# Block items kept out of the last key/value and the query steps, and two more own-row buffers

## The chip, the cores and the metric

The kernel runs on the 8 cores of one Trainium2 chip. A core has a matrix engine (TensorE, PE in the rows, with its weight loads apart as PEld), VectorE (DVE), ScalarE (ACT), GpSimd (POOL) and SyncE (SP), each with an instruction stream of its own, and 16 DMA engines that move data between HBM and the core's SBUF. The metric is the device time in microseconds (us) of the slowest core.

## What is computed

The input x is two sequences of 8192 rows of 1024 numbers. Each row is normalised, and the result xn goes two ways, whose results are both added to x: linear attention with a small MLP behind it, and a gated MLP whose operands are rounded to a 4-bit grid in blocks of 16.

```python
xn = layernorm(x)
# way 1: n1 = rmsnorm(xn); q, k, v = n1 @ qkv_w.T, 16 heads of 64
q, k = exp(-0.5*q*q), exp(-0.5*k*k)
kv = einsum('bhnd,bhne->bhde', k, v)        # over all rows of a sequence
out = (q @ kv) / (q @ k.sum(rows) + 1e-6)
x1 = xn + gamma * (out @ proj_w.T + proj_b)
way1 = x1 + gamma * (gelu(rmsnorm(x1) @ conv1_w.T + b1) @ conv2_w.T + b2)
# way 2: Q rounds blocks of 16: scale = max|block|/6, then to 0, .5, 1, 1.5, 2, 3, 4, 6
h = silu(Q(xn) @ Q(w_gate).T) * (Q(xn) @ Q(w_up).T)      # 2816 wide
way2 = Q(h) @ Q(w_down).T
y = x + way1 + way2
```

## The kernel before

Four cores share a sequence. Every core makes keys and values for its whole sequence (64 tiles of 128 rows, T_all) and everything else for its own quarter (16 tiles, T_own). The program is a list of beats that make_plan writes, and all engines go through it in the same order:

- 64 **kv** beats, one tile each: key and value products (L1296), their squares and exponentials, and the sums over rows. DVE takes the statistics of the rows, two tiles at a time (L966, every second beat), ScalarE writes the normalised tile (L722), and SP loads x and the transposed tile.
- **fin**: DVE casts the sums into the bfloat16 weights kvbd and ksbd (L1088 and L1089, six of each).
- 8 **qn** beats: the query products of the first 512 own rows, on TensorE (L1329), the square and exponential (ScalarE, L782), the two small products with ksbd and kvbd (L1355 is the first), and the normalise on DVE (L1026 into phb).
- 16 **proj** beats, one own tile each, which the prediction calls output steps 0 to 15: projection, the residual add on DVE (add_x1), and the row norm that makes xn2: ScalarE squares and sums (L822), DVE scales (scale_xn2), a DMA stores xn2 to memory, from where it is later loaded transposed. POOL rebuilds xn from x (x_norm, L1198), adds (x_sum) and stores the sum. In the first eight, TensorE also does the remaining queries, two a step, and DVE their normalises. SP loads the rows of x (xo_load, into the buffers xo), and the transposed weight tiles of the gated MLP into a ring (ring_load).
- 44 **unit** beats (the products of gate and up, L1449) mixed with 16 **conv1** and 16 **conv2** beats (the other MLP, L1467 and L1478), then 16 **down** beats (L1496). Two engines fold scales into the conv weights first: c1_fold on ScalarE and c2_fold on POOL, which wait until the projection is through and the sums of all own tiles are stored.

Rounding a 128x1024 piece of data to the grid is one **item**, spread over this program: g, u and d are 128 rows of w_gate, w_up and w_down, x is an own tile, h a piece of the hidden rows. An item runs as: load by POOL's queue; scale half on DVE (L1000 maximum of each block, L1003, L1006 reciprocal, L1008 product); Abs on ScalarE one beat later (L795 into mag); round half on DVE (L1015 and L1018), two beats behind the scale half in kv beats and one later on; product with the scale on POOL (L1167), and store. POOL then loads the next item of the same slot. There are six slots (val0 to val5 in the rows below) until two beats before the last kv beat, and four after. Two more kinds have no DVE part: p is 128 rows of proj_w times gamma on POOL (L1176), w a query weight folded on ScalarE.

Where items go is set by credits in make_plan: each beat adds what it has to spare on DVE (cd) and POOL (cp), each item takes 6.0 from cd and 3.2 from cp, and as long as both suffice, up to three items from the list jobs go into the beat:

```python
room = 3
while jobs and room and kind != 'unit':
    k = jobs[0][0]
    if cd < dve.get(k, 0.0) or cp < pool[k]:
        break
```

Within a beat, jobs(b) on DVE comes behind the beat's other DVE work, and writes the scale half of a new item and the round half of an old one by turns. An engine takes its instructions in order.

The buffers xo0 to xo3 hold the own tiles 0 to 15 in turn: tile t is loaded at step t - 2, once the sum of tile t - 4 is stored.

Of the kernel before, what the change touches and what calls it, by code (L numbers as in the profile page):

```python
# [8 lines left out]
F32 = mybir.dt.float32  # L9
# [6 lines left out]
C = 1024  # L16
# [52 lines left out]
def make_plan(T_all, T_own):  # L69
# [34 lines left out]
    for b, (kind, a) in enumerate(beats):  # L104
# [8 lines left out]
        elif kind == 'fin':  # L113
            cd += 8.0
            cp += 12.0
        elif kind == 'qn':
            cd += 1.5
            cp += 2.0
        elif kind == 'proj':
            cd += 3.8 if a < T_own // 2 else 0.5  # L120
            cp += 2.4 if a < T_own // 2 else 0.0
        elif kind == 'unit':
            cd -= 1.0
            cp += 4.2
            items.append(Item('h', a, b))
        elif kind == 'conv1':
            cd += 6.0
            cp += 6.9
        elif kind == 'conv2':
            cd += 4.6  # L130
            cp += 5.0
        room = 3
        while jobs and room and kind != 'unit':
            k = jobs[0][0]
            if cd < dve.get(k, 0.0) or cp < pool[k]:
                break
# [11 lines left out]
def build_nc(S_batch, S_core):  # L148
# [114 lines left out]

    es = ExitStack()
# [18 lines left out]
    L_xo = sems('l_xo', 4)  # L283
    L_oa = sems('l_oa', 4)
# [151 lines left out]
    xo = [at(f'xo{i}', [128, C], F32, A0 + (96 + 4 * i) * KB) for i in range(4)]  # L436
# [65 lines left out]
    def sync_program(engine):  # L502
# [22 lines left out]
        def xo_load(t):  # L525
            if t >= 4:
                sp.wait_ge(L_oa[t % 4], 16 * (t // 4))
            else:
                sp.wait_ge(P_v, 2 * T_all)
            engine.dma_start(xo[t % 4][:],  # L530
                             d_x[OG0 * 512 + t * 128:OG0 * 512 + (t + 1) * 128, :]
                             ).then_inc(L_xo[t % 4], 16)
# [96 lines left out]
        for b, (kind, a) in enumerate(beats):  # L629
# [58 lines left out]
    def scalar_program(engine):  # L688
# [445 lines left out]
    def gpsimd_program(engine):  # L1134
# [54 lines left out]
        def x_norm(t):  # L1189
            gp.wait_ge(L_xo[t % 4], 16 * (t // 4 + 1))  # L1190
# [7 lines left out]
            engine.tensor_scalar(x1[t % 3][:], xo[t % 4][:], own_r[:, t:t + 1],  # L1198
                                 own_n[:, t:t + 1], ALU.mult, ALU.add).then_inc(G_n, 1)

        def x_sum(t):
            gp.wait_ge(V_x1, 2 * t + 2)
            gp.wait_ge(G_n, t + 1)
            engine.tensor_tensor(xo[t % 4][:], x1[t % 3][:], xo[t % 4][:], ALU.add
                                 ).then_inc(G_xo, 1)
            gp.wait_ge(G_xo, t + 1)
            engine.dma_start(d_oa[t * 128:(t + 1) * 128, :], xo[t % 4][:]
                             ).then_inc(L_oa[t % 4], 16)

        def c2_fold(f):  # L1210
            gp.wait_ge(P_pj, 2 * T_own)
            for k in range(4):
                gp.wait_ge(L_oa[k], 16 * (T_own // 4))
# [4 lines left out]
        def oat_load(t):  # L1218
            gp.wait_ge(L_oa[t % 4], 16 * (t // 4 + 1))
# [345 lines left out]
```

## Time and profile before

| What | Value |
|---|---|
| time, median of 3 runs | 1504.38 us (1502.89 to 1507.51) |
| profiled execution: span of the slowest core, core 4 | 1488.0 us |
| spans of the eight cores | 1476.3 to 1488.0 us |
| TensorE busy | 1347.6 us, 91% |
| DVE busy | 1063.1 us, 71% |
| ScalarE busy | 687.8 us, 46% |
| POOL busy | 547.6 us, 37% |
| chain that ended last, by engine | PE 40%, DVE 23%, issue 14%, DMA 14% |
| time of the output steps in the span | 605.6 to 735.8 us |

The span runs from the first to the last instruction of a core; what lies between it and a run's time is outside the profile. All times of rows are us from the start of core 4's span. A row of a timeline gives the start, the duration, engine, line, instruction, operands (out<-in), shape and how many of them follow one another; in square brackets stands how long the engine was idle before it and what ended that. The shares are averages over stages that differ: DVE is busy over 90% of much of the key/value stage and about 10% of the down stage.

### The profile page before, as it was taken

The numbers are of one execution on the slowest core, as the hardware profiler recorded it, in microseconds if no ns is written. First come the engines' busy times: TensorE is split into PE (matmuls) and PEld (weight loads), VectorE is DVE, ScalarE is ACT, GpSimd is POOL, SyncE is SP. The second block draws the span as 40 slices with busy tenths as digits, with TensorE's granted clock in tenths as the row PEclk, the third lists the DMA queues.
The fourth block names the chain that finished last, engine by engine and source line by source line (L and its number), as shares of the span: only waits on it lengthen the run. The fifth ranks groups of instructions, "written<-read, shape, count | busy, mean of one in ns | idle before, by whom it ended". The sixth has DMA issues, their size and how long they took to land.

```text
span 1488.0 us, 20700 instructions; the slowest of 8 cores (1476.3 to 1488.0 us)
## 1 busy us (share of the span) xinstructions
PE 1347.6 (91%) x6496; PEld 613.4 (41%) x6496; DVE 1063.1 (71%) x1256; ACT 687.8 (46%) x1017; POOL 547.6 (37%) x474
## 2 busy tenths in 40 slices
PE   2899999898999986898787869999999999999998
PEld 1344444443444432333233324444444456444433
DVE  4498999998999968698369998879788767111111
ACT  4578776565788845776352433235324421300000
POOL 3233444555333434458616573334333323100000
PEclk9899999999999997999899989999999999999999
DMA  9798889787553359468992635625534159895981
GB/s 296 217 235 235 238 228 225 228 235 211 160 142 100 114 175 232 111 186 205 224 288 86 169 100 117 146 85 107 99 100 121 36 106 177 187 199 128 183 174 71
DMA packets 273866, 248.38 MB, mean 167 GB/s; under 512 B 224848, under 2 KB 224864, under 8 KB 273760
## 3 DMA queue, kind: packets, MB, share of 16 engines
q1 hardware_dynamic: 234768, 113.85, 37.3%
q0 software_dynamic: 30928, 108.05, 22.5%
q10 hardware_dynamic: 8064, 25.17, 5.7%
q8 instruction: 54, 0.88, 0.3%
q14 instruction: 52, 0.43, 0.1%
HBM read 129.56 MB, written 64.49 MB: 130 GB/s over the span
## 4 chain that ended last, share of the span: by engine, by line
PE 40%; DVE 23%; issue 14%; DMA 14%; POOL 4%; SPq 2%; ACT 2%; DVEq 1%; ACTq 0%; POOLq 0%
PE ps L1449 15%; PE ps L1496 8%; PE ps L1478 7%; DVE val L1015 6%; PE ps L1467 5%; DVE scl L1000 5%; DVE scl L1003 3%; DVE bnb L966 3%; DMA val<-w_up 3%; DVE inv L1006 2%; PE ps L1329 2%; DMA val<-w_gate 2%; SPq L592 2%; POOL out L1167 2%; PE ps L1371 2%
## 5 line engine op out<-in xcount | busy, mean ns | idle before, releaser
L1296 PE MATMUL ps<-w,xT 128*128 128x512 bf16 x2048 | 465.8, 385 | 35.4 <-ACT vext L771 16.1
L1167 POOL TENSOR_TENSOR out<-val,scl 128x1024 bf16<-128x1024 f32 x126 | 249.4, 1979 | 513.6 <-DVE val L1018 513.3
L1449 PE MATMUL ps<-rg,xqT 128*128 128x512 bf16 (+1 forms) x1536 | 315.8, 366 | 25.1 <-DVE val L1111 25.1
L1296 PEld LDWEIGHTS ps<-w,xT 128*128 128x128 bf16 x2048 | 198.8, 99 | 274.7 <-issue 58.7
L1449 PEld LDWEIGHTS ps<-rg,xqT 128*128 128x128 bf16 x1536 | 150.4, 99 | 186.0 <-issue 39.3
L1008 DVE TENSOR_TENSOR val<-val,inv 128x1024 f32<-128x1024 f32 x126 | 182.9, 1452 | 13.5 <-DVE inv L1006 0.5
L795 ACT ACTIVATE mag<-val 128x1024 f32<-128x1024 f32 x126 | 132.0, 1051 | 124.0 <-DVE val L1008 122.5
L1015 DVE SCALAR_TENSOR_TENSOR val<-mag,val 128x1024 f32<-128x1024 f32 x126 | 164.7, 1307 | 20.8 <-ACT mag L795 20.8
L1018 DVE SCALAR_TENSOR_TENSOR val<-mag,val 128x1024 f32<-128x1024 f32 x126 | 167.2, 1327 | 13.5 <-DVE val L1015 0.5
L1000 DVE TENSOR_REDUCE scl<-val 128x64 f32<-128x1024 f32 x126 | 151.9, 1206 | 25.8 <-DMA val<-w_down 9.9
L1496 PE MATMUL ps<-wd,hqT 128*128 128x512 bf16 x704 | 153.8, 382 | 3.3 <-DMA hqT<-hqd 3.3
L917 ACT ACTIVATE val<-ps 128x512 f32<-128x512 f32 (+1 forms) x96 | 53.2, 560 | 174.0 <-PE ps L1449 166.2
L1467 PE MATMUL ps<-x2T,c 128*128 128x512 bf16 x512 | 116.4, 383 | 14.7 <-ACT hdT L937 14.3
L722 ACT ACTIVATE xn<-xb,nall,rall 128x1024 bf16<-128x1024 f32 x64 | 79.2, 1240 | 97.6 <-DVE nall L983 89.7
L1125 DVE TENSOR_TENSOR yo<-ps,yo 128x512 f32<-128x512 f32 x32 | 22.1, 691 | 135.0 <-PE ps L1496 135.0
L1478 PE MATMUL ps<-c,hdT 128*128 128x512 bf16 x512 | 115.9, 379 | 0.9 <-ACT hdT L937 0.9
L1496 PEld LDWEIGHTS ps<-wd,hqT 128*128 128x128 bf16 x704 | 69.1, 98 | 87.8 <-issue 6.2
L966 DVE BATCH_NORM_STATS2 bnb<-xb 128x6 f32<-128x512 f32 x128 | 79.5, 679 | 25.4 <-DMA xb<-x_all 25.3
L1003 DVE TENSOR_SCALAR scl<-scl 128x64 f32<-128x64 f32 x126 | 80.1, 636 | 13.4
L1111 DVE TENSOR_TENSOR val<-val,ps 128x512 f32<-128x512 f32 (+1 forms) x96 | 59.1, 637 | 38.4 <-PE ps L1449 36.8
L1467 PEld LDWEIGHTS ps<-x2T,c 128*128 128x128 bf16 x512 | 49.5, 98 | 79.5 <-issue 23.2
L771 ACT CAST vext<-ps 128x512 bf16<-128x512 f32 x128 | 73.4, 575 | 18.2 <-PE ps L1296 18.1
(91 smaller groups left out, 1253.0 us busy)
## 6 DMA issues: line engine op xcount, KB each, us to landing
xb<-x_all SPq DMA_DIRECT2D x64, 512.0 KB, 5.4
cst<-conv_wT SPq DMA_DIRECT2D x32, 512.0 KB, 6.5
val<-w_gate POOLq DMA_DIRECT2D x22, 512.0 KB, 5.7
val<-w_up POOLq DMA_DIRECT2D x22, 512.0 KB, 6.0
val<-w_down POOLq DMA_DIRECT2D x22, 512.0 KB, 5.6
hqd<-out POOLq DMA_DIRECT2D x44, 256.0 KB, 2.8
xo<-x_all SPq DMA_DIRECT2D x16, 512.0 KB, 4.5
oad<-xo POOLq DMA_DIRECT2D x16, 512.0 KB, 4.6
```

Source lines behind the costliest of these rows:

```text
L795: engine.activation(mag[sl][:], val[sl][:], AF.Abs, scale=P22).then_inc(A_abs, 1)
L1000: engine.tensor_reduce(scl[sl][:].unsqueeze(2), blk(val[sl][:]), AX.X, ALU.max, apply_absolute_value=True).then_inc(V_max, 1)
L1003: engine.tensor_scalar(scl[sl][:], scl[sl][:], SC6, 1e-12, ALU.mult, ALU.max).then_inc(V_scl, 1)
L1008: engine.tensor_tensor(blk(val[sl][:]), blk(val[sl][:]), inv[sl][:].unsqueeze(2).broadcast_to([128, 64, QB]), ALU.mult).then_inc(V_u, 1)
L1015: engine.scalar_tensor_tensor(val[sl][:], mag[sl][:], M22, val[sl][:], ALU.max, ALU.add).then_inc(V_t, 1)
L1018: engine.scalar_tensor_tensor(val[sl][:], mag[sl][:], M22, val[sl][:], ALU.max, ALU.subtract, reverse1=True).then_inc(V_r, 1)
L1167: engine.tensor_tensor(blk(out[sl][:]), blk(val[sl][:]), scl[sl][:].unsqueeze(2).broadcast_to([128, 64, QB]), ALU.mult).then_inc(G_out, 1)
L1296: mm = engine.matmul(bank[:], xt[:, kc, i * 128:(i + 1) * 128], wq_[part, kc][:, hh * 512:(hh + 1) * 512], start=kc == 0, stop=kc == 7)
L1449: mm = engine.matmul(bank[:, 0:w], xqT[kc][:, t * 128:(t + 1) * 128], ring[occ % 2][m][kc][:, 0:w], start=kc == 0, stop=kc == 7)
L1467: mm = engine.matmul(B[6 + m % 2][:], c1[kc][:, m * 128:(m + 1) * 128], x2T[kc][:], start=kc == 0, stop=kc == 7)
L1478: engine.matmul(B[6 + hh][:], hdT[m][:, i * 128:(i + 1) * 128], c2[m][:, hh * 512:(hh + 1) * 512], start=m == 0, stop=False)
L1496: mm = engine.matmul(B[2 * (t % 4) + hh][:], hqT[g % 2][kc][:, i * 128:(i + 1) * 128], wd[kc][hh][:], start=kc == 0, stop=kc == 21)
```

## The change

There are two parts. The first is in make_plan. A kv beat takes at most two jobs, and only one of them may be an item with a DVE part (an x item counts); the last two kv beats, fin and the qn beats except qn3 and qn7 take none. The credits of proj, conv1 and conv2 beats are raised. The order of jobs stays. From kv beat 24 to 30, g and u items that stood two to a beat now stand in successive beats, and p0 to p3 go to the beat of the u item. Of the last weights, g20, u20, g21 move from kv 59 and 60 to kv 59, 60 and 61; u21, before in kv 61, is in qn3. The items d0 to d3, before in kv 62, 63 and fin, are in qn7 and output steps 0, 2 and 3; d4 to d10, before in qn3, qn7 and output steps 1 to 7, are in steps 4, 6, 7 and 14, and three in conv beats. All later d items come later; the last is in beat 144 instead of 141.

The second part is the own rows. There are six xo buffers. The new xo4 and xo5 lie where the last quarter of xT is, and are loaded after the last query (P_q at NQ). Tiles 10 and 11 use them; tiles 12 to 15 use the buffers of tiles 6 to 9 instead of 8 to 11. SP issues the loads of 10 and 11 at step 8, of 12 and 13 at step 9, of 14 at step 10 and of 15 at step 11. The folds also wait until the two new buffers are stored.

```diff
         elif kind == 'proj':
-            cd += 3.8 if a < T_own // 2 else 0.5
+            cd += 4.2 if a < T_own // 2 else 0.8
...
         elif kind == 'conv1':
-            cd += 6.0
+            cd += 6.9
             cp += 6.9
         elif kind == 'conv2':
-            cd += 4.6
+            cd += 5.6
             cp += 5.0
         room = 3
+        if kind == 'kv':
+            room = 2 if a < T_all - 2 else 0
+        elif kind == 'fin' or (kind == 'qn' and a % 4 != 3):
+            room = 0
         while jobs and room and kind != 'unit':
...
+            if kind == 'kv' and k in dve and items and items[-1].beat == b:
                 break
...
+    xo_buf = [(t if t < 10 else t - 6) % 4 if t < 10 or t >= 12 else t - 6
+              for t in range(T_own)]
...
-    L_xo = sems('l_xo', 4)
-    L_oa = sems('l_oa', 4)
+    L_xo = sems('l_xo', 6)
+    L_oa = sems('l_oa', 6)
...
-                if 4 <= a + 2 < T_own:
+                if 4 <= a + 2 < 10:
                     xo_load(a + 2)
+                for t in {8: (10, 11), 9: (12, 13), 10: (14,), 11: (15,)}.get(a, ()):
+                    xo_load(t)
...
         def c1_fold(f):
             ac.wait_ge(P_pj, 2 * T_own)
+            for k in range(4, 6):
+                ac.wait_ge(L_oa[k], xo_all[k])
```

DVE at the turn from fin to the query steps, before. The casts and the first three instructions of d2's scale half stand ahead of these rows; val0 to val3 hold d0 to d3, and phb0_0 is the first normalised query.

```order
L1008 TENSOR_TENSOR val2_66<-val2_66,inv2_90 128x1024
L1015 SCALAR_TENSOR_TENSOR val0_64<-mag0_70,val0_64 128x1024
L1018 SCALAR_TENSOR_TENSOR val0_64<-mag0_70,val0_64 128x1024
L1000 TENSOR_REDUCE scl3_85<-val3_67 128x64
L1003 TENSOR_SCALAR scl3_85<-scl3_85 128x64
L1006 RECIPROCAL inv3_91<-scl3_85 128x64
L1008 TENSOR_TENSOR val3_67<-val3_67,inv3_91 128x1024
L1015 SCALAR_TENSOR_TENSOR val1_65<-mag1_71,val1_65 128x1024
L1018 SCALAR_TENSOR_TENSOR val1_65<-mag1_71,val1_65 128x1024
L1026 TENSOR_TENSOR phb0_0_166<-ps0,zz0_212 128x512
```

The same place now (lines of the new file; L1045 is the normalise, L1107 and L1108 are the casts, L1019 opens a scale half). The scale half behind the fourth normalise is u21's.

```order
L1107 CAST kvbd_62<-ps6 64x2x64
L1108 CAST ksbd_63<-ps6 64x2x64
L1107 CAST kvbd_62<-ps6 64x2x64
L1108 CAST ksbd_63<-ps6 64x2x64
L1045 TENSOR_TENSOR phb0_0_166<-ps0,zz0_214 128x512
L1045 TENSOR_TENSOR phb0_1_167<-ps2,zz1_215 128x512
L1045 TENSOR_TENSOR phb0_2_168<-ps0,zz0_214 128x512
L1045 TENSOR_TENSOR phb0_3_169<-ps2,zz1_215 128x512
L1019 TENSOR_REDUCE scl3_85<-val3_67 128x64
L1022 TENSOR_SCALAR scl3_85<-scl3_85 128x64
```

Between the casts and the first four normalises no item is left; before, two scale halves and two round halves stood ahead of the first normalise, and two more round halves behind it.

DVE in kv beats 24 and 25, before, behind the statistics of a pair (xb2, xb3): in beat 25 g11 (val1) and u11 (val2) are scaled, and g10 (val4) and u10 (val5) rounded.

```order
L971 BN_AGGR mv_57<-bnb0_55 128x2 x2
L1000 TENSOR_REDUCE scl1_83<-val1_65 128x64
L1003 TENSOR_SCALAR scl1_83<-scl1_83 128x64
L1006 RECIPROCAL inv1_89<-scl1_83 128x64
L1008 TENSOR_TENSOR val1_65<-val1_65,inv1_89 128x1024
L1015 SCALAR_TENSOR_TENSOR val4_68<-mag4_74,val4_68 128x1024
L1018 SCALAR_TENSOR_TENSOR val4_68<-mag4_74,val4_68 128x1024
L1000 TENSOR_REDUCE scl2_84<-val2_66 128x64
```

And now, behind the same pair:

```order
L990 BN_AGGR mv_57<-bnb0_55 128x2 x2
L1019 TENSOR_REDUCE scl5_87<-val5_69 128x64
L1022 TENSOR_SCALAR scl5_87<-scl5_87 128x64
L1025 RECIPROCAL inv5_93<-scl5_87 128x64
L1027 TENSOR_TENSOR val5_69<-val5_69,inv5_93 128x1024
L1019 TENSOR_REDUCE scl1_83<-val1_65 128x64
L1022 TENSOR_SCALAR scl1_83<-scl1_83 128x64
L1025 RECIPROCAL inv1_89<-scl1_83 128x64
L1027 TENSOR_TENSOR val1_65<-val1_65,inv1_89 128x1024
L1034 SCALAR_TENSOR_TENSOR val4_68<-mag4_74,val4_68 128x1024
L1037 SCALAR_TENSOR_TENSOR val4_68<-mag4_74,val4_68 128x1024
L1002 SCALAR_TENSOR_TENSOR nall_61<-mv_57,rall_60 128x2
```

The scale half of u10 (val5) is in beat 24 instead of 23, and that of u11 has moved out of beat 25.

SP's queue at output steps 7 to 10, before. Each rg line is a transposed load into the weight ring, one kc of gate and up per step from step 8; xo1 is the load of tile 9, and xo2, xo3, xo0 are those of tiles 10 to 12.

```order
L530 DMA xo1_207<-x_all 128x1024
L530 DMA xo2_208<-x_all 128x1024
L548 DMA_TRANSPOSE rg1_0_0_235<-wgq 128x512
L548 DMA_TRANSPOSE rg1_1_0_243<-wuq 128x512
L530 DMA xo3_209<-x_all 128x1024
L548 DMA_TRANSPOSE rg1_0_1_236<-wgq 128x512
L548 DMA_TRANSPOSE rg1_1_1_244<-wuq 128x512
L530 DMA xo0_206<-x_all 128x1024
L548 DMA_TRANSPOSE rg1_0_2_237<-wgq 128x512
```

And now, where xo4 and xo5 are tiles 10 and 11, and xo2, xo3, xo0 tiles 12 to 14:

```order
L545 DMA xo1_207<-x_all 128x1024
L545 DMA xo4_210<-x_all 128x1024
L545 DMA xo5_211<-x_all 128x1024
L563 DMA_TRANSPOSE rg1_0_0_237<-wgq 128x512
L563 DMA_TRANSPOSE rg1_1_0_245<-wuq 128x512
L545 DMA xo2_208<-x_all 128x1024
L545 DMA xo3_209<-x_all 128x1024
L563 DMA_TRANSPOSE rg1_0_1_238<-wgq 128x512
L563 DMA_TRANSPOSE rg1_1_1_246<-wuq 128x512
L545 DMA xo0_206<-x_all 128x1024
```

Two loads that stood behind the first ring transposes now stand ahead of them, and tile 12's load comes one pair of transposes sooner.

## Rows read from the trace of the kernel before

**Rows 1.** by stage: us, busy (instructions) PE, PEld, DVE, ACT, POOL; clock, DMA, GB/s
```profile
605.00:680.00 75.00, 71.73 (x308) 28.65 (x307) 60.61 (x68) 52.74 (x96) 41.01 (x30) 0.98 0.55 148
...
680.00:736.00 56.00, 43.26 (x157) 14.99 (x156) 32.12 (x38) 23.27 (x49) 37.73 (x27) 0.85 0.86 223
...
903.00:1212.00 309.00, 305.04 (x1393) 134.03 (x1392) 253.73 (x285) 110.77 (x139) 108.71 (x97) 1.00 0.44 102
```

**Rows 2.** timeline of TensorE, 540 to 610 us: start us, us, instruction, wait ended
```profile
547.07 1.89 PE L1329 MATMUL ps<-xT,w 128*128 128x512 bf16 x8
...
555.35 9.36 PE L1329 MATMUL ps<-xT,w 128*128 128x512 bf16 x32 [6.39 <-ACT qsq L782]
...
579.78 0.59 PE L1355 MATMUL ps<-phb,ksbd 128*128 128x512 bf16 x1 [7.33 <-DVE phb L1026]
...
595.85 1.89 PE L1329 MATMUL ps<-xT,w 128*128 128x512 bf16 x8
...
597.58 0.38 PE L1355 MATMUL ps<-phb,ksbd 128*128 128x512 bf16 x1
...
605.56 3.00 PE L1329 MATMUL ps<-xT,w 128*128 128x512 bf16 x8
```

**Rows 3.** timeline of DVE, 540 to 580 us
```profile
550.01 1.22 DVE L1000 TENSOR_REDUCE scl<-val 128x64 f32<-128x1024 f32 x1 [9.08 <-DMA val<-w_down]
...
562.47 0.34 DVE L1088 CAST kvbd<-ps 64x192 bf16<-64x192 f32 x1
...
578.95 0.69 DVE L1026 TENSOR_TENSOR phb<-ps,zz 128x512 bf16<-128x512 f32 x1
```

**Rows 4.** timeline of DVE, 236 to 370 us
```profile
236.85 1.22 DVE L1000 TENSOR_REDUCE scl<-val 128x64 f32<-128x1024 f32 x1 [1.60 <-DMA val<-w_gate]
...
249.39 2.46 DVE L966 BATCH_NORM_STATS2 bnb<-xb 128x6 f32<-128x512 f32 x4
...
283.93 2.46 DVE L966 BATCH_NORM_STATS2 bnb<-xb 128x6 f32<-128x512 f32 x4
...
313.27 2.47 DVE L966 BATCH_NORM_STATS2 bnb<-xb 128x6 f32<-128x512 f32 x4
...
330.77 2.46 DVE L966 BATCH_NORM_STATS2 bnb<-xb 128x6 f32<-128x512 f32 x4
...
368.54 2.46 DVE L966 BATCH_NORM_STATS2 bnb<-xb 128x6 f32<-128x512 f32 x4
```

**Rows 5.** timeline of DVE at the end of the key/value steps
```profile
500.17 1.21 DVE L1000 TENSOR_REDUCE scl<-val 128x64 f32<-128x1024 f32 x1
...
504.28 1.22 DVE L1015 SCALAR_TENSOR_TENSOR val<-mag,val 128x1024 f32<-128x1024 f32 x1
...
506.75 1.21 DVE L1000 TENSOR_REDUCE scl<-val 128x64 f32<-128x1024 f32 x1
```

**Rows 6.** timeline of ScalarE in the query steps
```profile
577.56 0.58 ACT L782 ACTIVATE qsq<-ps 128x512 f32<-128x512 f32 x1
...
580.07 0.58 ACT L782 ACTIVATE qsq<-ps 128x512 f32<-128x512 f32 x1
```

**Rows 7.** timelines of DVE and POOL at 362 us
```profile
362.19 3.90 DVE L1008 TENSOR_TENSOR val<-val,inv 128x1024 f32<-128x1024 f32 x1
...
362.63 2.37 POOL L1176 TENSOR_TENSOR out<-val,gamsb 128x1024 bf16<-128x1024 f32 x1
```

**Rows 8.** timeline of TensorE at 688 us
```profile
688.50 0.59 PE L1355 MATMUL ps<-phb,ksbd 128*128 128x512 bf16 x1 [4.42 <-DVE phb L1026]
```

**Rows 9.** waits: who waited <- for whom: us in total, times, longest us
```profile
ACT xn L822 <- DMA xn2d<-xn: 19.9, 4, 6.2
...
POOL x L1198 <- DMA xo<-x_all: 11.2, 4, 4.7
```

**Rows 10.** timeline of ScalarE, row norms 10 and 15
```profile
704.38 1.06 ACT L822 ACTIVATE xn<-x 128x1024 bf16<-128x1024 f32 x1
...
737.80 1.06 ACT L822 ACTIVATE xn<-x 128x1024 bf16<-128x1024 f32 x1 [6.22 <-DMA xn2d<-xn]
```

More of the change, by code:

```diff
@@ L135, in make_plan @@
             if cd < dve.get(k, 0.0) or cp < pool[k]:
+                break
+            if kind == 'kv' and k in dve and items and items[-1].beat == b:
                 break
@@ L262, in build_nc @@
     assert f == 32, f
+    xo_buf = [(t if t < 10 else t - 6) % 4 if t < 10 or t >= 12 else t - 6
+              for t in range(T_own)]
+    xo_use = [16 * xo_buf[:t + 1].count(xo_buf[t]) for t in range(T_own)]
+    xo_all = [16 * xo_buf.count(k) for k in range(6)]
     es = ExitStack()
@@ L435, in build_nc @@
     pj = [at(f'pj{kc}', [128, C], BF16, A0 + (80 + 2 * kc) * KB) for kc in range(8)]
-    xo = [at(f'xo{i}', [128, C], F32, A0 + (96 + 4 * i) * KB) for i in range(4)]
+    xo = [at(f'xo{i}', [128, C], F32, A0 + (96 + 4 * i if i < 4 else 40 + 4 * i) * KB)
+          for i in range(6)]
     qsq = [at(f'qsq{i}', [128, 512], F32, A0 + (136 + 2 * i) * KB) for i in range(2)]
@@ L525, in xo_load @@
         def xo_load(t):
-            if t >= 4:
-                sp.wait_ge(L_oa[t % 4], 16 * (t // 4))
-            else:
-                sp.wait_ge(P_v, 2 * T_all)
-            engine.dma_start(xo[t % 4][:],
+            k = xo_buf[t]
+            if xo_use[t] > 16:
+                sp.wait_ge(L_oa[k], xo_use[t] - 16)
+            elif k < 4:
+                sp.wait_ge(P_v, 2 * T_all)
+            else:
+                sp.wait_ge(P_q, NQ)
+            engine.dma_start(xo[k][:],
                              d_x[OG0 * 512 + t * 128:OG0 * 512 + (t + 1) * 128, :]
-                             ).then_inc(L_xo[t % 4], 16)
+                             ).then_inc(L_xo[k], 16)
         def ring_load(occ, kcs):
@@ L1189, in x_norm @@
         def x_norm(t):
-            gp.wait_ge(L_xo[t % 4], 16 * (t // 4 + 1))
+            xk = xo[xo_buf[t]]
+            gp.wait_ge(L_xo[xo_buf[t]], xo_use[t])
             gp.wait_ge(V_own, T_own // 2)
@@ L1197, in x_norm @@
                 gp.wait_ge(P_kv, T_all)
-            engine.tensor_scalar(x1[t % 3][:], xo[t % 4][:], own_r[:, t:t + 1],
+            engine.tensor_scalar(x1[t % 3][:], xk[:], own_r[:, t:t + 1],
                                  own_n[:, t:t + 1], ALU.mult, ALU.add).then_inc(G_n, 1)
@@ L1203, in x_sum @@
             gp.wait_ge(G_n, t + 1)
-            engine.tensor_tensor(xo[t % 4][:], x1[t % 3][:], xo[t % 4][:], ALU.add
+            k = xo_buf[t]
+            engine.tensor_tensor(xo[k][:], x1[t % 3][:], xo[k][:], ALU.add
                                  ).then_inc(G_xo, 1)
             gp.wait_ge(G_xo, t + 1)
-            engine.dma_start(d_oa[t * 128:(t + 1) * 128, :], xo[t % 4][:]
-                             ).then_inc(L_oa[t % 4], 16)
+            engine.dma_start(d_oa[t * 128:(t + 1) * 128, :], xo[k][:]
+                             ).then_inc(L_oa[k], 16)
         def c2_fold(f):
             gp.wait_ge(P_pj, 2 * T_own)
-            for k in range(4):
-                gp.wait_ge(L_oa[k], 16 * (T_own // 4))
+            for k in range(6):
+                gp.wait_ge(L_oa[k], xo_all[k])
             gp.wait_ge(L_cw[fold_st[f]], 16 * fold_use[f])
@@ L1218, in oat_load @@
         def oat_load(t):
-            gp.wait_ge(L_oa[t % 4], 16 * (t // 4 + 1))
+            gp.wait_ge(L_oa[xo_buf[t]], xo_use[t])
             if t >= 2:
```

## The prediction

> **What bounds the kernel now.** I read the table by stage first. From 903 to 1212 us TensorE is busy 305 of 309 us [rows 1], so nothing that helps VectorE (DVE) is worth anything there, and DVE still has 55 us idle. Between 547 and 736 us TensorE is the one that idles. Its rows name who ended the waits: ScalarE after 6.39 us, DVE after 7.33 us [rows 2]. The DVE rows say what DVE was doing instead [rows 3]: it sat 9.08 us for the load of d0 until 550.01, scaled d0 and d1, and only at 562.47 reached the casts that make kvbd and ksbd, although TensorE had gone on from the last key/value product at 547.07 [rows 2]. ScalarE takes its work in order too: it held the Abs of d0, queued ahead of the first query square, until d0 was scaled, which is the 6.39 us. After the casts came d2 and d3, and the first normalise stood behind them until 578.95. So block items that can be done at any time stand ahead of work that TensorE waits for.
>
> In the key/value steps the bound is DVE, from about step 24 on: the statistics of one pair of tiles start 17.27 us apart in the bunched steps (249.39 to 283.93 is two pairs) and 18.42 us apart later, where there is one item per step (313.27 to 368.54 is three) [rows 4]. At the end of the stage, without statistics, an item costs DVE 4.11 us for the scale half and 2.47 us for the round half, 6.58 us in all [rows 5].
>
> **The last steps (fin and query steps).** Before, the items up to d4 and the scale half of d5 were ahead of the first output step; now d0's scale half is the last. With none in steps 62 to 64, DVE is done before TensorE is: from 506.75, the scale of x15, come four scale halves (x15, g20, u20, g21) and six round halves (x13 to x15, g20, u20, g21), 4 x 4.11 + 6 x 2.47 = 31.3 us, which ends at 538; 9 us of waits would still not pass 547. The twelve casts then run under the five queries left at 547.07, 1.73 us each (595.85 to 597.58 is one) [rows 2], so TensorE is through with these at 555.7. From there ScalarE sets the pace of the query steps with 2.51 us, square to square [rows 6], which is more than a query and its two small products: 555.7 + 1.7 for the first query + 8 x 2.51 = 577.5. u21 still sits in query step 3: ScalarE must wait there for its scale half (4.11 us, against 2.51 us of its own work) and do its Abs; I take 2.7 us (bounds 0 and the whole item, 6.6). Then the last normalise and two small products stand ahead of the query that opens the output steps, about 1.8 us. That query starts at 582, where it stood at 605.56 [rows 2]: **23.6 us gained**, bounds 19.7 (u21 whole) and 26.3 (u21 free).
>
> **The bunched key/value steps (23 to 30).** Items and projection rows move by one step; no work goes. The two lighter pairs come first now: g11 is scaled at 236.85, when its load lands [rows 4], in either order; one item's time later, at 243.4, the statistics of step 26 start instead of at 249.39. From there four pairs run in the pattern with one item per step. With the cheapest pair of that pattern, 17.5 us (313.27 to 330.77), the statistics of step 34 start at 313.4, as before (313.27); with the mean of the two behind it, 18.9 us, at 319. Why the even pattern is dearer shows in one place: POOL's product for a projection row starts at 362.63 inside DVE's multiplication, which takes 3.90 us, until POOL's has ended [rows 7]; in the bunched pattern this product falls after the statistics. Between 0 and +5.7 I take **+2**: the first of the four follows a light pair, as the one of 17.5 us does.
>
> The Trainium skill (SBUF — State Buffer, Who interferes with whom) says that a DVE instruction with two SBUF inputs and a GpSimd instruction that reads SBUF exclude each other for a whole instruction. The 3.90 us row agrees. By that rule alone each of the four products could cost a further 2.4 us, +9.6 instead of +2, and the sum would be 1493.
>
> **The output steps 0 to 8.** They now hold six scale halves and seven round halves where there were five and six: 6.6 us more for DVE, which is busy 60.6 of 75 us there [rows 1], so that 14 idle us hide it in the mean. They don't at the end: step 7 has only a scale half (d10) before, and TensorE waits 4.42 us at 688.50 for the normalise behind it [rows 8]; now step 7 holds d6's scale and d5's round, 2.47 us more. Steps 2 to 4 hold three items in a row, where at most two stood. Bounds 0 and 6.6; I take **+2.5**, the one end that shows.
>
> **The last output steps (9 to 15).** The two buffers let tiles 12 to 15 of x_all be loaded two steps earlier. POOL waited for such loads 11.2 us in four waits [rows 9], and x_norm, add_x1 and TensorE queue behind POOL. Taken alone that is up to 11.2 us. But the row norm on ScalarE waits for the store of the xn2 buffer used two tiles earlier, 19.9 us in four waits [rows 9], and each such store is only issued behind the next row norm: norm, issue, landing, norm. From 704.38 to 737.80 are five turns of that loop, 6.7 us each [rows 10]; of these 33.4 us the waits for stores are over half, and the norms with their small steps most of the rest. The change adds no xn2 buffer. The wait for x_all gives way to that for the store, and the end of the stage gains 0 to 3 us. Against it, d7 is now in step 14, 6.6 us of DVE work ahead of the last normalised row, about half of it under the landing of a store. The stage: **0**, bounds -10 (rival a) and +4.
>
> What could differ is the landing. The DMA engines are 0.86 busy from 680 to 736 us [rows 1]. The Trainium skill (DMA: Bandwidth & Descriptors, Issuing engines are not separate DMA queues) says that transfers of all issuing engines interleave on the same 16. By it the earlier loads, and the transposes of the weight ring that no longer stand behind an x_all load on SP's queue, meet the xn2 stores sooner and leave the last one freer; both lie within the bounds.
>
> **Units and convs.** Three more items (11 for 8) stand between 903 and 1212 us, in 13 conv steps: 3 x 6.58 = 19.7 us against 55 idle us of DVE [rows 1]; **+0.5**, bounds 0 and 6. The folds' new waits, on the stores of tiles 10 and 11, come long after these: nothing.
>
> **Sum.** -23.6 + 2 + 2.5 + 0 + 0.5 = -18.6 us. The profiled span is 1488.0 us and the median of the runs 1504.38, so 16.4 us lie outside the span and are left as they are: 1469.4 + 16.4 = 1485.8, say **1486**.
>
> **Rivals.** (a) The buffers pay as well: if the waits for the xn2 stores shrink by half, 10 us of the 19.9 go: 1476. For it speaks that ring transposes and x_all loads now come earlier than the last stores; against it that the same bytes move in less time. (b) The gain is half returned: the even pattern costs 5.7, the output steps the whole 6.6, d7 4, in all -23.6 + 16.3 + 0.5 = -6.8: 1498. For it speaks that DVE is the bound at both ends of the moved stretch; against it the 14 and 55 idle us. (c) Slower: DVE becomes the bound of the units and convs. Its 253.7 busy us there contain eight items; less 8 x 6.58 that is 201, and eleven items at a price c give 201 + 11c. To lose more than the 19.1 us won elsewhere this must pass 309 + 19.1, so it decides from c = 11.6 us. At 13 us it is 344, TensorE waits 35 us, and the time is 1504.4 - 19.1 + 35 = 1520. Such a price is paid only where several of an item's instructions meet a POOL product; TensorE has 4 us without work in that stretch now.
>
> **How the numbers follow.** Forecast 1486 (1479 to 1494): 0.55. (a) 1476: 0.16, of which 0.04 lies below 1474. (b) 1498: 0.21, of which 0.08 lies above 1499.9. (c) 1520: 0.08. About 0.3%, 4.5 us, is what a measurement can tell from no change. Faster by more (below 1499.9): 0.55 + 0.16 + 0.13 = 0.84; within: 0.08; slower: 0.08. The range that leaves out 0.04 + 0.08 + 0.08 = 2 in 10: 1474 to 1500.
>
> **What would show it.** Right: the casts start below 548 us on this scale, no wait over 3 us for a normalise before the output steps, and these open 20 to 26 us earlier; statistics of step 34 no earlier than before; no wait of POOL on x_all after tile 10, but row norms still 6 to 7 us apart; no TensorE waits on DVE from 903 us on. Wrong: the output steps open less than 15 us earlier, TensorE waits on DVE in the conv steps, or row norms come 5 us apart.

## The result, and the profile after

The changed kernel took 1483.53 us (median of seven runs), against 1502.89 us for the kernel before in as many. Without one disturbed run of each, on which one half of the chip granted a lower clock, the runs lie at 1477.23 to 1492.09 and at 1497.34 to 1507.51 us, and the ratio is 0.9883 (95% interval 0.9852 to 0.9914). The forecast was 1486 us in 1474 to 1500. The head of the page, from core 1, its slowest:

```profile
span 1475.3 us, 20701 instructions; the slowest of 8 cores (1464.7 to 1475.3 us)
PE 1342.7 (91%) x6496; PEld 611.6 (41%) x6496; DVE 1054.7 (71%) x1256; ACT 689.0 (47%) x1017; POOL 543.6 (37%) x474
```

TensorE's busy time fell by 5 us only (from 1347.6), so most of the gain is idle time. To see where, I took a few starts from the trace of every core, in both profiled executions. The table has the differences between the medians of the eight cores, us.

| Stretch | before | after | change | forecast |
|---|---|---|---|---|
| statistics of step 22 to those of step 34 | 95.9 | 103.0 | +7.1 | +2 |
| to the last key/value product | 227.2 | 228.4 | +1.2 | 0 |
| to the eighth normalise (fin, query steps) | 63.8 | 39.7 | -24.1 | -23.6 |
| to the first unit (output steps) | 129.5 | 129.8 | +0.3 | +2.5 |
| to the end | 748.0 | 746.9 | -1.1 | +0.5 |

Taken core by core first, the changes are +7.0, +1.4, -23.3, -0.5 and +1.1 in the median: the signs of the last two rows depend on how the median is taken. The first term is far from the forecast, and the output steps lie 2 to 3 us under it. The rows below are core 4's, the core of the rows before. Fin and the query steps, on DVE and then on TensorE (columns as in [rows 2]):

```profile
557.46 0.35 DVE L1107 CAST kvbd<-ps 64x192 bf16<-64x192 f32 x1 [5.87 <-PE ps L1360]
```

```profile
557.12 10.52 PE L1350 MATMUL ps<-xT,w 128*128 128x512 bf16 x48
...
592.61 3.62 PE L1350 MATMUL ps<-xT,w 128*128 128x512 bf16 x8
```

At the casts DVE now waits for the last product (L1360), not TensorE for DVE; 48 query products run without a break, where 6.39 and 7.33 us of waiting stood in [rows 2]. The query that opens the output steps comes 35.5 us behind the start of the last queries (557.12 to 592.61), where it came 58.5 us behind (547.07 to 605.56).

Not all of this is idle time. From the last key/value product to that query the cores run the same 165 matmuls. TensorE was busy with them for 40.1 us of 64.7 before and for 34.6 us of 41.4 now (medians of the cores), at a mean granted clock of 0.83 and 0.96; busy time times clock is 33 us in both. Before, the clock was down behind the waits of 7.33 and 4.03 us (0.67 of full speed from 580 to 590 us), and eight query products took

```profile
588.96 3.62 PE L1329 MATMUL ps<-xT,w 128*128 128x512 bf16 x8
```

where eight take 1.89 us at 547.07 [rows 2]: about twice as long, as between the two clock levels of 1.2 and 2.4 GHz. So the waits cost their own length and another 5.5 us.

The same core's DVE and POOL in steps 26 to 29, where g and u items now alternate:

```profile
248.69 2.46 DVE L985 BATCH_NORM_STATS2 bnb<-xb 128x6 f32<-128x512 f32 x4
...
259.87 1.22 DVE L1019 TENSOR_REDUCE scl<-val 128x64 f32<-128x1024 f32 x1 [2.49 <-DMA val<-w_gate]
261.19 2.43 DVE L1022 TENSOR_SCALAR scl<-scl 128x64 f32<-128x64 f32 x1
...
268.06 2.46 DVE L985 BATCH_NORM_STATS2 bnb<-xb 128x6 f32<-128x512 f32 x4
```

```profile
251.96 0.53 POOL L1180 DMA_DIRECT2D val<-w_gate  x1
...
261.19 2.37 POOL L1195 TENSOR_TENSOR out<-val,gamsb 128x1024 bf16<-128x1024 f32 x1
```

This pair of steps, from statistics to statistics, takes 19.37 us, and two things are in it: a wait for the load of the next w_gate rows, issued at 251.96 and there only at 259.87, and a 0.20 us instruction (L1022) that takes 2.43 us while POOL multiplies a projection row.

The waits that moved (who <- for whom: total, times, longest):

```profile
ACT xn L841 <- DMA xn2d<-xn: 32.5, 8, 9.4
...
DVE scl L1019 <- DMA val<-w_gate: 11.4, 7, 2.5
```

POOL's waits for x_all (11.2 us in [rows 9]) are gone, those of the row norms for xn2 stores grew from 19.9 to 32.5 (median of the cores: 21.4 to 30.4), and those of DVE for w_gate from 5.6 to 11.4 (4.8 to 14.0). The row norms of tiles 10 to 15 came 7.3 us apart on average, against 6.7 before; single ones 4.0 to 11.1 us. By stage, core 4 (columns as in [rows 1]):

```profile
680.00:736.00 56.00, 47.87 (x186) 17.60 (x186) 35.23 (x39) 20.55 (x43) 38.51 (x28) 0.92 1.01 237
...
903.00:1212.00 309.00, 305.04 (x1423) 136.71 (x1422) 270.87 (x302) 109.70 (x140) 117.75 (x106) 1.00 0.42 108
```

DVE is busy for 17 us more between 903 and 1212 us, and TensorE is busy for 305.04 us of it, as before.

### The profile page after: what moved, and what is told of

Its sections match the earlier page's. It is cut to its first block, busy times and chain, and to the rows that moved or that the text cites. A ratio compares the mean times of both kernels' runs of the same rounds, so it can differ in the third digit from the quotient of the medians.

```text
span 1475.3 us, 20701 instructions; the slowest of 8 cores (1464.7 to 1475.3 us)
## 1 busy us (share of the span) xinstructions
PE 1342.7 (91%) x6496; PEld 611.6 (41%) x6496; DVE 1054.7 (71%) x1256; ACT 689.0 (47%) x1017; POOL 543.6 (37%) x474
## 4 chain that ended last, share of the span: by engine, by line
PE 44%; DVE 18%; DMA 15%; issue 12%; ACT 4%; POOL 3%; SPq 2%; DVEq 0%; ACTq 0%; POOLq 0%
PE ps L1470 15%; PE ps L1517 8%; PE ps L1499 8%; PE ps L1488 5%; DVE val L1034 5%; DMA val<-w_gate 4%; DVE scl L1019 4%; DMA xn2d<-xn 3%; PE ps L1317 3%; DMA val<-w_up 3%; PE ps L1350 2%; DVE scl L1022 2%; SPq L607 2%; DVE bnb L985 2%; POOL out L1186 2%
## 5 line engine op out<-in xcount | busy, mean ns | idle before, releaser
L1186 POOL TENSOR_TENSOR out<-val,scl 128x1024 bf16<-128x1024 f32 x126 | 246.0, 1952 | 520.5 <-DVE val L1037 520.3
L1027 DVE TENSOR_TENSOR val<-val,inv 128x1024 f32<-128x1024 f32 x126 | 186.4, 1480 | 13.9 <-DVE inv L1025 0.9
L1037 DVE SCALAR_TENSOR_TENSOR val<-mag,val 128x1024 f32<-128x1024 f32 x126 | 167.9, 1332 | 13.8 <-DVE val L1034 0.9
L1019 DVE TENSOR_REDUCE scl<-val 128x64 f32<-128x1024 f32 x126 | 152.0, 1206 | 29.0 <-DMA val<-w_gate 15.3
L985 DVE BATCH_NORM_STATS2 bnb<-xb 128x6 f32<-128x512 f32 x128 | 79.5, 680 | 35.5 <-DMA xb<-x_all 35.5
L1025 DVE RECIPROCAL inv<-scl 128x64 f32<-128x64 f32 x126 | 69.7, 553 | 13.0
L1022 DVE TENSOR_SCALAR scl<-scl 128x64 f32<-128x64 f32 x126 | 69.3, 550 | 13.4
```

The lines of the kernel that those rows point to most:

```text
L985: engine.bn_stats(bn[:, i * 12 + hf * 6:i * 12 + hf * 6 + 6], xb[n % 6][:, hf * 512:(hf + 1) * 512]).then_inc(V_bn, 1)
L1019: engine.tensor_reduce(scl[sl][:].unsqueeze(2), blk(val[sl][:]), AX.X, ALU.max, apply_absolute_value=True).then_inc(V_max, 1)
L1027: engine.tensor_tensor(blk(val[sl][:]), blk(val[sl][:]), inv[sl][:].unsqueeze(2).broadcast_to([128, 64, QB]), ALU.mult).then_inc(V_u, 1)
L1037: engine.scalar_tensor_tensor(val[sl][:], mag[sl][:], M22, val[sl][:], ALU.max, ALU.subtract, reverse1=True).then_inc(V_r, 1)
L1186: engine.tensor_tensor(blk(out[sl][:]), blk(val[sl][:]), scl[sl][:].unsqueeze(2).broadcast_to([128, 64, QB]), ALU.mult).then_inc(G_out, 1)
```

## The experiments

Each kernel was compared with the kernel before on its own chip; the ratios compare, the times less so. Stretches are differences between medians over the cores, as in the table, unless it says core by core; the lengths of pairs of steps are medians over the cores. The experiments are numbered in the order in which they ran, and stand here by question.

**Where the seven us of the key/value steps come from.** The first experiment has the old placement in steps 23 to 30 alone:

```diff
-            room = 2 if a < T_all - 2 else 0
+            room = 3 if a < 58 else 2 if a < T_all - 2 else 0
...
-            if kind == 'kv' and k in dve and items and items[-1].beat == b:
+            if kind == 'kv' and a >= 58 and k in dve and items and items[-1].beat == b:
```

> The changed kernel, with the old placement of items in key/value steps 23 to 30 (g, u and projection row together at odd steps) and everything else as changed. If the seven to eight us that the key/value stage lost come from the one-item rule there, the stretch from the statistics of step 22 to those of step 34 goes back from 103 to 96 us (medians over the cores), the last key/value product comes 7 us earlier, and the time is about 1476 us against 1483 of the changed kernel (ratio to the kernel before about 0.983). If DVE's lead at the end of the stage only moves the wait (to the casts, which already waited 5.9 us for the last key/value product in the changed kernel), the gain is under 2 us.

Ratio 0.9826 (0.9800 to 0.9851). Steps 22 to 34 take 96.3 us, as before the change. From the statistics of step 22 to the end it is 1236.4 us, 11 less than in the changed kernel; by the ratios it is 9. So the spreading of those steps is a loss, and nothing gives it back later.

Is it the load of the next w_gate rows, or the collision of DVE with POOL's product? The fourth kernel keeps the even order and only turns DVE's two halves round:

```diff
             old = [it for it in by_round[b] if it.quant]
+            if 23 <= b < 43:
+                while old:
+                    round_blocks(old.pop(0))
             for it in by_beat[b]:
```

> The changed kernel, where DVE in key/value steps 23 to 42 does the round half of the older item ahead of the scale half of the newer one. Nothing is added. Theory of the load: in the even pattern DVE waits for the load of the next w_gate rows (14 us in the stage against 5 before), because POOL issues that load only after the product behind the round half. With the round half first the load is issued 4 us earlier; the waits fall from 14 to under 4 us, the stretch from step 22 to step 34 goes from 103 to 96 us or less, and the time is 1470 to 1476 us. Rival, the collision of POOL's products with DVE as the prediction had it: the waits for w_gate give way to longer DVE instructions, the stretch stays at 101 to 104 us and the time within 2 us of the changed kernel's.

Ratio 0.9841 (0.9803 to 0.9879). The waits for w_gate are gone (none on six of eight cores, 1.0 and 0.4 us on the others). POOL issues that load behind the product that waits for the round half, so the order of the halves sets when it is issued. The load itself also took longer in the changed kernel: 7.7 us from issue to landing in steps 26 to 31 (median of 24 loads), against 4.9 us before (16 loads) and 5.3 us here (24); why is not shown, and neither is how much of the wait is due to which. Steps 22 to 34 still take 99.2 us, between the two theories: every pair from step 26 on now takes 18.11 us. What is left shows in one DVE row and one POOL row:

```profile
343.35 3.38 DVE L1034 SCALAR_TENSOR_TENSOR val<-mag,val 128x1024 f32<-128x1024 f32 x1
```

```profile
343.12 2.52 POOL L1198 TENSOR_TENSOR out<-val,gamsb 128x1024 bf16<-128x1024 f32 x1
```

The round instruction takes 1.22 us elsewhere. To isolate this, the eighth experiment, on the fourth, moves the projection rows to every second of the steps 43 to 57 (in the list of jobs they stand behind u19, and one is taken at odd steps only):

```diff
+        if r == 19:
+            jobs += [('p', k) for k in range(8)]
...
+            if k == 'p' and (a % 2 == 0 or a < 43 or items[-1].kind == 'p'):
+                break
```

> The fourth experiment's kernel (even order, round half first) with the eight projection rows moved from steps 24 to 38 into every second of the steps 43 to 57, beside the own tiles. It isolates the product of the projection row on POOL: in the fourth experiment one DVE instruction per pair takes 3.38 instead of 1.22 us while that product runs, and each pair takes 18.11 us. If that collision is the whole of the rest, the pairs from step 24 to 40 take 15.9 to 16.1 us, and the stretch 22 to 34 falls from 99.2 to about 91 us. What the projection rows cost in the later steps is open: 0 if they fall beside the statistics, up to 2.2 us a row, so a time between 17 us less than the fourth experiment and the same. If the pairs stay over 17.5 us, the collision is not the cause.

Ratio 0.9818 (0.9786 to 0.9850). The pairs from step 26 to 40 take 15.95 to 16.25 us, the stretch 90.8. So this collision is 2.16 us a pair. In the later steps it came back, now on the short scale instruction: pairs of 16.7 instead of 15.33 us from step 46 on:

```profile
458.59 1.69 DVE L1026 TENSOR_SCALAR scl<-scl 128x64 f32<-128x64 f32 x1
```

```profile
457.85 2.37 POOL L1202 TENSOR_TENSOR out<-val,gamsb 128x1024 bf16<-128x1024 f32 x1
```

So the ninth kernel, on the fourth, leaves the rows in steps 24 to 38 and has POOL multiply each one step later, behind the other products of that step and when DVE begins the next statistics:

```diff
-        it.round_beat = it.beat + (2 if it.beat < last_kv else 1)
+        it.round_beat = it.beat + (3 if it.kind == 'p' else 2 if it.beat < last_kv else 1)
...
                 gp.wait_ge(L_const[4], 16)
+                gp.wait_ge(V_nmr, (it.round_beat + 7) // 2 + 1)
```

> The fourth experiment's kernel (even order, round half first), where POOL makes the product of a projection row one step later and only when DVE has written the shift ahead of the next statistics; its place in the plan is the same. The eighth experiment took the projection rows away from steps 24 to 38 and the pairs fell from 18.11 to 15.95 us, but in steps 43 to 57 the rows cost 1.4 us a pair. If statistics (2.47 us for a pair) don't exclude POOL, the product (2.4 to 2.5 us) fits under them: pairs of 16 us from step 26 to 42 and still 15.33 us later, so that the last key/value product comes 308 us after the statistics of step 22, against 323 in the first experiment, 327 in the fourth and 318 in the eighth; time 10 to 15 us under the first experiment, ratio about 0.973 to 0.976. Rival: POOL, held back by its new wait, delays the products behind it and so the loads of the next items; DVE waits for w_up or w_gate instead, pairs of 17 us or more, ratio 0.982 or above.

```profile
277.48 2.47 DVE L992 BATCH_NORM_STATS2 bnb<-xb 128x6 f32<-128x512 f32 x4
```

```profile
277.77 2.36 POOL L1206 TENSOR_TENSOR out<-val,gamsb 128x1024 bf16<-128x1024 f32 x1 [0.61 <-DVE nall L1009]
```

Statistics and product run side by side at their usual length. The pairs from step 26 to 40 take 15.95 to 16.03 us, the later ones 15.33, and the last key/value product comes 309.1 us behind the statistics of step 22 (331.4 in the changed kernel; on two of the eight cores it is 4 us more than on the others). The ratio, 0.9762, has a wide interval on this chip (0.9619 to 0.9905); the trace carries the finding.

What the traces of these kernels put DVE's time in steps 22 to 34 down to (means of the eight cores, us; "longer" is what instructions take beyond the length of the shortest tenth of their kind on that core):

| Kernel | stretch | waits for loads | longer beside a projection row's product | longer beside POOL's other work |
|---|---|---|---|---|
| before | 96.0 | 0.8 | 8.6 | 5.6 |
| changed | 102.6 | 12.0 | 7.8 | 1.4 |
| first | 96.0 | 0.8 | 8.6 | 5.6 |
| fourth | 99.2 | 0.0 | 8.7 | 9.6 |
| eighth | 90.8 | 0.0 | 0.0 | 9.9 |
| ninth | 91.6 | 0.0 | 0.2 | 9.0 |

So the collision with the projection rows is as dear in the old order as in the new one and isn't what sets them apart; taking it out is a gain for both. The new order costs 11 us of waits for loads and saves 5 us beside POOL's products. The fourth experiment takes all the waits away, but has 9 us of longer instructions in their place, and so wins back only 3.4 of the 6.6 us.

The seventh experiment went the other way: the first kernel with the items of steps 31 to 42 bunched as well.

```diff
+            room = 0 if 22 <= a < 42 and a % 2 == 0 else 3 if a < 58 else 2 if a < T_all - 2 else 0
```

> The first experiment's kernel with the items of key/value steps 31 to 42 bunched as well (two and a projection row at odd steps, none at even ones). If the even order is dearer for DVE through the waits for loads and the place of the projection row's product, the five pairs from step 34 to 44 take 17.3 us each where they have a projection row, against 17.6 to 18.9; stretch 34 to 46 goes from 103.0 to about 99 us and the time falls by 3 to 4 us (ratio about 0.980). If the order is not the cause but the stretch of the program, 103 us and no change.

Ratio 0.9850 (0.9803 to 0.9896), steps 34 to 46 in 104.1 us: no gain, against my expectation. The pairs from step 34 to 40 take 17.4 to 19.4 us. Bunching is no cure; in this run u, p and g stand in another order than in steps 23 to 30, and the product falls elsewhere again.

**The two buffers.** The second experiment is the plan alone (the diff's part in make_plan, without the rest), the third the buffers alone (the rest without that part):

> The changed plan alone, with four xo buffers as before. My theory: the buffers pay nothing, because the row norms wait for the xn2 stores instead. Then POOL waits some 11 us for x_all again, the waits of the row norms for the xn2 stores fall from 30 back to 20 us, and the time is within 3 us of the changed kernel's (1481 to 1487 us; ratio about 0.988). Rival: the buffers pay part of those 11 us; then this is 5 to 10 us slower than the changed kernel (1488 to 1493, ratio 0.991 to 0.995).

> The kernel before with only the two added xo buffers. My theory: 0 to 3 us faster than the kernel before (1500 to 1503, ratio 0.998 to 1.000), POOL's waits for x_all near 0 and the row norms' waits for xn2 stores about 30 us. Rival: the buffers pay 5 to 10 us on their own (ratio 0.993 to 0.997).

The plan alone: 0.9903 (0.9869 to 0.9938). The buffers alone: 0.9978 (0.9940 to 1.0017). The waits did as expected: with four buffers POOL waits 11.1 to 13.8 us for x_all on every core, and the row norms 13.7 to 21.8 us for stores; with six, 0 to 1.8 and 23.7 to 29.4. From the ninth output step to the first unit, core by core, the buffers bring 6.3 us in the changed plan (57.1 to 50.8) and 5.6 in the old one (53.7 to 48.1; medians of the six cores whose records of the projection are complete). This is more than my 0 to 3 us. How much of it reaches the end is open: from the last key/value product to the end it is 5.3 us (921.7 to 916.4) and 5.5 us (941.3 to 935.8) between the medians, but 1.8 and 3.0 us core by core; the two ratios lie between my theory's values (0.988; 0.998 to 1.000) and the rival's (from 0.991; to 0.997), with intervals that take in both. TensorE's waits for the residual add show the gain in the stage. On core 4 the last three were 1.76, 1.53 and 5.03 us before; now four of the last five are 0.35 us or less:

```profile
698.91 1.89 PE L1392 MATMUL ps<-pj,phb 128*128 128x512 bf16 x8 [0.34 <-DVE x L1053]
...
715.69 2.99 PE L1392 MATMUL ps<-pj,phb 128*128 128x512 bf16 x8 [3.01 <-DVE x L1053]
```

Is the loop of row norm and store what is left? The fifth kernel, on the first, issues the store of tile t - 2 ahead of the row norm of t - 1:

```diff
-                if a >= 1:
-                    row_rms(a - 1)
                 if a >= 2:
                     xn2_store(a - 2)
+                if a >= 1:
+                    row_rms(a - 1)
```

> The first experiment's kernel (old placement in steps 23 to 30), where ScalarE issues the store of xn2 of tile t - 2 ahead of the row norm of tile t - 1 instead of behind it. My account of the output steps 9 to 15: norm, issue, landing, norm is one loop, 6 to 7 us a turn, since each store is issued only behind a norm that waits for the store ahead. If so, the stores now overlap by two, the row norms' waits for xn2 stores fall from about 29 us to under 15, the units start 5 to 10 us earlier and the time is about 1460 (ratio 0.976 to 0.980 against 0.9826). Rival: the DMA engines are full there (share 1.01 between 680 and 736 us), so two stores in flight land later each; the waits stay over 22 us and the time within 2 us.

The waits for stores fall to 7.4 to 12.6 us on seven cores (20.8 on one); TensorE's last wait of 3 us is 0.35 on core 4. But from the ninth output step to the first unit TensorE takes 46.3 us, only 2 less than the 48.4 of the first kernel, and the ratio, 0.9845 (0.9784 to 0.9905), shows no gain over the first kernel's 0.9826; its interval is too wide to show 2 us. The loop was real, but most of these waits were beside the path.

**The items left in query and output steps.** The sixth experiment has u21 in step 62 instead of query step 3, on the first kernel:

```diff
-            room = 3 if a < 58 else 2 if a < T_all - 2 else 0
-        elif kind == 'fin' or (kind == 'qn' and a % 4 != 3):
+            room = 3 if a < 58 else 2 if a < T_all - 1 else 0
+        elif kind == 'fin' or (kind == 'qn' and a != 7):
```

> The first experiment's kernel with u21 in key/value step 62 instead of query step 3; nothing else moves. The prediction put 2.7 us on u21 in the query steps (bounds 0 and 6.6), and the casts wait 5.9 us for the last key/value product, so that u21's 6.6 us fit almost under that wait. Expected: from the last key/value product to the eighth normalise 37 us instead of 39.8, casts at most 1 us later, 2 to 3 us faster than the first experiment (ratio 0.980 to 0.981). Rival: DVE runs over at the end of the stage (the collisions of its last round halves with POOL), casts 2 us or more later; then the time is the same.

Ratio 0.9801 (0.9773 to 0.9830). From the last key/value product to the eighth normalise: 37.1 us instead of 39.8, and the casts no later. 2.7 us is the price that the prediction took for u21.

The eleventh has fewer items in the output steps, on the changed kernel:

```diff
+        elif kind == 'proj':
+            room = 1 if a in (0, 2, 4, 6) else 0
```

> The changed kernel with items in output steps 0, 2, 4 and 6 only (d1 to d4); d5, d6 and d7 go to the conv steps, which hold 17 instead of 14 d items behind the last output step. It prices two terms. Output steps: the prediction put +2.5 us on the two items more in steps 0 to 8, and in the changed kernel TensorE waits 3.0 us for a normalise in step 4 and 4.6 in step 9. If items are the cause, both waits shrink below 1.5 us and the output stage is 4 to 7 us shorter. Units and convs: DVE was 270 of 309 us busy there in the changed kernel (254 before); three items more are 20 us, so 290 of 309. If DVE does not bound it, at most 1 to 2 us come back and the kernel is 3 to 5 us faster than the changed one (ratio about 0.985 to 0.986). Rival, the slower case of the prediction: DVE becomes the bound of units and convs, TensorE's waits for DVE there grow by 5 us or more, ratio 0.990 or above.

Ratio 0.9974 (0.9913 to 1.0035): most of the change's gain is lost, though the output stage went from 129.8 to 122.2 us. DVE did not become the bound: TensorE's waits for it in the units are 24.6 us (median of the cores), 28.0 in the changed kernel. The loss stands at the start of the down steps:

```profile
1314.89 30.47 PE L1519 MATMUL ps<-wd,hqT 128*128 128x512 bf16 x133 [17.13 <-DMA hqT<-hqd]
```

SP loads the weights of w_down only when all d items are stored, and the hidden rows behind them; d21 stood in beat 151 instead of 144. On every core these loads begin within 0.5 us of the landing of the last d item's store, and TensorE waits 14.9 to 19.9 us. A slower end exists, but by this mechanism, which neither my expectation nor the prediction had. (On two cores the last key/value steps were also 18 us longer, in a part that the edit doesn't touch: their granted clock was 0.81 from 340 to 500 us, that of core 4 was 0.97.) In the output steps the edit did nearly what was expected: the waits of 3.0 and 4.6 us are gone, and one of 2.46 us has come where I had expected none over 1.5.

**All that paid, together**: the tenth experiment is the ninth kernel with u21 in step 62 and the stores ahead.

> The ninth experiment's kernel with u21 in step 62 (sixth experiment) and the stores of xn2 ahead of the row norm (fifth). By the runs so far u21 brings 2 to 3 us from the last key/value product to the eighth normalise (39.8 to 37.1), and the store order 0 to 3 us (TensorE's last wait of 3 us in the output steps). If these add up: 3 to 5 us under the ninth experiment, the fastest of all, ratio about 0.970 to 0.974. Rival: DVE bounds the units that follow, and what is won ahead is waited for there; then the ratio is that of the ninth experiment within 0.002.

Ratio 0.9727 (0.9663 to 0.9791), 1461.45 us: faster than the kernel before, and than the changed one, whose interval begins at 0.9852. From the statistics of step 22 to the end it takes 1217.0 us, the changed kernel 1247.8, the kernel before 1264.4. u21 and the ninth experiment's key/value stage add up (309.1 and 36.9 us); the store order brings the 2 us of the fifth experiment again (46.4 us from the ninth output step to the first unit).

## Why the prediction was right, and where it was not

**Fin and query steps (-23.6; measured -24.1, or -23.3 core by core): right in the main.** The casts start 0.2 us behind the end of the last key/value sum, where they came 16 us behind it (medians of the cores); TensorE runs the left queries without a wait; no wait for a normalise is over 1.91 us there; u21 costs the 2.7 us that were taken between 0 and 6.6. DVE's lead was 5.9 us, not the 9 that I allowed for. The sign to look for, output steps opening 20 to 26 us earlier, holds against the end of the key/value stage (58.5 to 35.5 us). On the scale that I named it does not: they open 13 us earlier on this core, less than the 15 us that I had called a sign of being wrong, and the casts start at 557.46 and not below 548 us. The core was 8 us later at the statistics of step 22 already, and I had put the signs on a scale that such a shift moves. That part of the gain is a higher clock, 5.5 us, the prediction didn't say; it is in its number, since the query steps were priced from rows at the higher clock.

**Steps 23 to 30 (+2, bounds 0 to +5.7; measured +7.1, and 8.3 to the end of the stage): wrong, outside the bounds.** The two light pairs came out as said (26 us between the medians; 26.9 by my numbers). The step that failed is "with the cheapest pair of that pattern, 17.5 us": the four pairs took 21.3, 17.9, 19.4 and 18.1 us, 77 instead of 70. The reason I gave was wrong too. I had the collision with POOL's product only in the even pattern, and said that in the bunched one it falls after the statistics. It falls there as well, on the short scale instruction. The kernel before, bunched:

```profile
253.42 2.22 DVE L1003 TENSOR_SCALAR scl<-scl 128x64 f32<-128x64 f32 x1
```

```profile
253.21 2.37 POOL L1176 TENSOR_TENSOR out<-val,gamsb 128x1024 bf16<-128x1024 f32 x1
```

What differs are the waits for loads, 11 us in these steps, 9 of them for w_gate, against 5 us less beside POOL's products. The rows with such waits were in the trace of before too, in the steps from 34 on, and I had read them as collisions. By the Trainium skill (SBUF — State Buffer, Who interferes with whom), a DVE instruction with two SBUF inputs contends with a GpSimd instruction that reads SBUF, tensor_scalar can take the shared ports too, and a DVE instruction with one input outside the two-port modes does not contend. The rows here agree: beside POOL's product the round instruction with its two inputs took 3.38 instead of 1.22 us and the tensor_scalar 2.43 instead of 0.20, while the statistics, with one input, kept their 2.47 us. By that rule alone I had written +9.6 for this term, which is nearer than my +2, but for a cost that was in the old order as well.

**Output steps 0 to 8 (+2.5): right in size, wrong in place.** From the first to the ninth projection TensorE takes 75.0 us instead of 71.6 (the six cores with complete records). I had put it on the wait in step 9; that is unchanged (4.42 to 4.63 us), and a new one stands behind the three items in a row:

```profile
650.95 0.38 PE L1376 MATMUL ps<-phb,ksbd 128*128 128x512 bf16 x1 [3.00 <-DVE phb L1045]
...
679.98 0.59 PE L1376 MATMUL ps<-phb,ksbd 128*128 128x512 bf16 x1 [4.63 <-DVE phb L1045]
```

**Output steps 9 to 15 (0, bounds -10 and +4; measured -3.1): in the bounds, with one part undersized.** The wait for x_all gave way to that for the store, as said. The plan alone costs 3.4 us here (53.7 to 57.1 us from the ninth step to the first unit, core by core), as I had it for d7, about half of 6.6. But the buffers bring 6 us in this stage where I wrote 0 to 3. The step behind it that failed is the loop as the bound: I counted all store waits as path, and the fifth experiment shows that TensorE waited for 2 us of them. By the Trainium skill (DMA: Bandwidth & Descriptors, Issuing engines are not separate DMA queues) the transfers of all issuers run on the same DMA engines and interleave. The trace agrees as far as it goes: the share from 680 to 736 us went from 0.86 to 1.01, and the store waits rose by 9 us. But the fifth experiment took most of these waits away by the order of issue alone, so shared engines are not shown to be their cause.

**Units and convs (+0.5; measured -1.1, or +1.1 core by core): no DVE bound, as said.** TensorE is busy 305.04 us between 903 and 1212 us in both kernels, with 17 us more on DVE (I had 19.7). Inside the term two things cancel: TensorE's waits for DVE in the first units grow (20.8 to 28.0 us in the median), and its waits for ScalarE in the convs shrink (15.6 to 11.3). Why they shrink was not tested.

**The sum.** -18.6 forecast, -16.9 between the medians of the spans. That it lies this near is partly luck: the 6 us missed in the key/value steps were made up for, 2 to 3 us by the output steps, which came out better than forecast, and up to 1.6 us by the units, as the median is taken. Rival (a) had half of its mechanism right (the buffers pay in their stage, though the waits for stores grew from 21.4 to 30.4 us instead of shrinking by half), (b) had the even pattern's cost, 5.7 against 8.3, but not the rest, and (c) did not occur.

## What to carry to other kernels

Take movable work out of the steps where another engine waits, and count what the new place costs there: here a third of the gain was lost on the way. Where loads are issued behind the product of an earlier item, the order of the halves on the engine ahead sets when the load is issued; doing the older half first removed 12 us of waits, though the time fell by 3 to 4 us only, since instructions that now met the other engine's work took longer. Count both. And place the product of one engine under instructions of the other that it doesn't exclude.

## What was not expected of the hardware

POOL's product of 2.4 to 2.5 us holds even a 0.20 us tensor_scalar on a 128x64 tile for 2.43 us, and a 1.22 us round instruction for 3.38; under the statistics both keep their length (2.47 and 2.36 us). That alone is 2.16 us of every 18.11 us pair. A 512 KB load of w_gate took 7.7 us from issue to landing in steps 26 to 31 of the changed kernel, against 4.9 us in the same steps before. And a wait of TensorE costs more than its length: behind waits of 7.33 and 4.03 us the same eight products took 3.5 to 3.6 us instead of 1.89.
